# Layer 0 of a cross-attention stack: four queries and four weighted values in a row, on halves of the array

### Which function is being tuned?

```python
def _cross_attention(q_in, kv_in, wq, bq, wk, bk, wv, bv, wo, bo, bias_k, bias_v):
    qh = (q_in @ wq + bq).reshape(b, q_len, H, K)      # H = 16 heads, K = 128
    kh = (kv_in @ wk + bk).reshape(b, t, H, K)         # t = 512, D = 512
    vh = (kv_in @ wv + bv).reshape(b, t, H, K)
    kh = jnp.concatenate([kh, jnp.broadcast_to(bias_k, (b, 1, H, K))], axis=1)
    vh = jnp.concatenate([vh, jnp.broadcast_to(bias_v, (b, 1, H, K))], axis=1)
    logits = jnp.einsum('bqhk,bthk->bhqt', qh, kh) / scale
    weights = jax.nn.softmax(logits, axis=-1)
    ctx = jnp.einsum('bhqt,bthk->bqhk', weights, vh).reshape(b, q_len, H * K)
    return ctx @ wo + bo
...
    h = _layer_norm(x, ln1_scale, ln1_offset)
    x = res + _cross_attention(h, xf_1, ...)
    h = _layer_norm(x, ln2_scale, ln2_offset)
    x = res + _cross_attention(h, xf_2, ...)
    h = gelu(_layer_norm(x, ...) @ w_fc1 + b_fc1) @ w_fc2 + b_fc2
    return x + h
```

### What was edited?

For twelve of the sixteen heads of each attention, Q and A become two products each, on 64 columns of the array (by_columns, which the feed-forward parts use already). The list of steps is made quad by quad: the four queries of the next quad and the four weighted values of this one stand in one row at the quad's end. The queries, the transposed probabilities and the weighted values get four slots each. The eviction of weighted values is a step of its own, E, one for all four products to be done, and each but a quad's first waits for the one before. W comes a quad later. The last quad of each attention keeps whole products, and half a value tile is drawn ahead between its last steps (F). A fourth raw query is loaded at the start.

```diff
-QRING = 3
+QRING = 4
...
+def together(n):
+
+    return n % H0 < H0 - QH
+
+
 def _work():
+
     o = [("K", 0), ("K", 1), ("LN", 0), ("V", 0, 0), ("V", 0, 1), ("N", 0), ("V", 0, 2), ("Q", 0), ("Q", 1)]
-    for n in range(NHEAD):
-        quad, j = divmod(n, QH)
-        h = n % H0
-        more = n + 2 < NHEAD
-
-        fill = [("V", quad + 1, t) if more else ("L1V", t) for t in range(KT)]
-        if h:
-            o.append(("T", n - 1))
-        o += [("S", n), ("R", n)]
-        if h == H0 - 2:
-            o.append(fill[0])
-        if h == H0 - 1:
-            o.append(("K", n + 1) if more else fill[1])
-
-        ahead = j if quad == 0 else j - 1
-        if 0 <= ahead < KT and (quad + 1) % (H0 // QH):
-            o.append(("V", quad + 1, ahead))
-        if h < H0 - 2:
-            o.append(("K", n + 2))
-        if h:
-            o.append(("A", n - 1))
-        if h < H0 - 2:
-            o.append(("Q", n + 2))
-        if h >= 2:
-            o.append(("W", n - 2))
-        if h == H0 - 1:
-            o += [("T", n), ("W", n - 1), ("A", n)]
-            if more:
-                o += [("W", n), ("LN", 1), ("K", n + 2), fill[1], ("N", 1), fill[2], ("Q", n + 1), ("Q", n + 2)]
-            else:
-                o += [fill[2], ("W", n)]
+    W = lambda n: [("W", n)] if n >= 0 else []
+    for n in range(0, NHEAD, QH):
+        quad, h, more = n // QH, n % H0, n + QH < NHEAD
+        tiles = [("V", quad + 1, t) if more else ("L1V", t) for t in range(KT)]
+        late = h < QH
+        split = [("E", n - QH + j) for j in range(QH)] if h else []
+        o += split[:1] + [("S", n), ("S", n + 1), ("R", n), ("R", n + 1)] + split[1:]
+        o += W(n - 4 if h else -1) + [tiles[0], ("K", n + 2), ("T", n)]
+        o += ([("Q", n + 2)] if late else []) + [("K", n + 3), ("T", n + 1)]
+        o += ([("Q", n + 3)] if late else []) + W(n - 3 if h else -1)
+        o += [("S", n + 2), ("S", n + 3), ("R", n + 2), ("R", n + 3)] + W(n - 2 if h else -1)
+        if together(n):
+            o += [tiles[1], ("K", n + 4), ("T", n + 2), ("K", n + 5), ("T", n + 3)] + W(n - 1 if h else -1)
+            o += [tiles[2]] + [("Q", n + QH + j) for j in range(QH)] + [("A", n + j) for j in range(QH)]
+            continue
+        last = tiles[1] if more else tiles[2]
+        o += [("A", n), ("E", n), ("K", n + 4) if more else tiles[1], ("A", n + 1), ("E", n + 1), ("W", n - 1), ("W", n),
+              ("T", n + 2), ("W", n + 1), ("T", n + 3), ("A", n + 2), ("E", n + 2), ("F", last, 0), ("A", n + 3),
+              ("E", n + 3), ("W", n + 2), ("F", last, 1), ("W", n + 3)]
+        o += [("LN", 1), last, ("K", n + 5), ("N", 1), tiles[2], ("Q", n + 4), ("Q", n + 5)] if more else [last]
     return o
 
...
+def whole(pe, out, stationary, moving, first, last):
+    return pe.matmul(out, stationary, moving, start=first, stop=last)
...
-            q, pt = Split(l0, "q", [P, 2, SQ]), l0("pt", [KW, 2, KT, SQ])
-            p, o = l0("p", [SQ, 2, SKP]), Split(l0, "o", [P, 3, SQ])
+            q, pt = Split(l0, "q", [P, QH, SQ]), l0("pt", [KW, QH, KT, SQ])
+            p, o = l0("p", [SQ, 2, SKP]), Split(l0, "o", [P, QH, SQ])
...
-                def tile_values(u, name, t):
-                    bank_turn(pe, u)
-                    for k in range(C):
+                def tile_values(u, name, t, chunks=None):
+
+                    ahead = [w[2] for w in ORDER if w[0] == "F" and w[1] == u]
+                    chunks = range(len(ahead), C) if chunks is None else chunks
+                    if chunks[0] == 0:
+                        bank_turn(pe, u)
+                    for k in chunks:
                         if t == 0:
                             split_ready(pe, name, k)
                         mm = products(pe, unit_bank(u)[0:KW, :], key_tile(k, t), vpart(name, k * D, D), k == 0,
                                       k == C - 1)
-                    mm.then_inc(proj_done, 1)
+                    if chunks[-1] == C - 1:
+                        mm.then_inc(proj_done, 1)
+
+                def F(u, k):
+                    tile_values(u, f"V{u[1]}" if u[0] == "V" else "l1v", u[-1], [k])
...
-                        mm = pe.matmul(unit_bank(("Q", n))[:, 0:SQ], qraw[:, n % QRING, k * P:(k + 1) * P], feature(k),
-                                       start=(k == 0), stop=(k == C - 1))
+                        product = by_columns if n % H0 >= QH else whole
+                        mm = product(pe, unit_bank(("Q", n))[:, 0:SQ], qraw[:, n % QRING, k * P:(k + 1) * P], feature(k),
+                                     k == 0, k == C - 1)
...
-                    if n:
+                    if n == 0:
+                        pe.wait_ge(brow_out, 2)
+                    elif j == 0 or not together(n):
                         pe.wait_ge(o_out, n)
-                    else:
-                        pe.wait_ge(brow_out, 2)
                     for t in range(KT):
-                        mm = pe.matmul(obank[:, j * SQ:(j + 1) * SQ], v[:, quad % 2, t, j * P:(j + 1) * P],
-                                       pt[:, n % 2, t, :], start=(t == 0), stop=(t == KT - 1))
+                        product = by_columns if together(n) else whole
+                        mm = product(pe, obank[:, j * SQ:(j + 1) * SQ], v[:, quad % 2, t, j * P:(j + 1) * P],
+                                     pt[:, n % QH, t, :], t == 0, t == KT - 1)
                     mm.then_inc(a_done, 1)
...
-                def A(n):
-                    act.wait_ge(a_done, n + 1)
+                def E(n):
                     a, h, (quad, j) = str(n // H0 + 1), n % H0, divmod(n, QH)
+
+                    act.wait_ge(a_done, QH * (quad + 1) if together(n) else n + 1)
+                    if j:
+                        act.wait_ge(o_out, n)
                     if j == 0 and quad + 1 < NQUAD:
 
                         act.wait_ge(v_row, quad + 1)
                         act.dma_start(vrow[:, :], d["vrows"][quad + 1:quad + 2, :]).then_inc(vrow_loaded, 16)
-                    if n >= 3:
-                        act.wait_ge(w_done, n - 2)
-                    nc.scalar.activation(o.high[:, n % 3, :], obank[:, j * SQ:(j + 1) * SQ], ACT.Identity,
+                    if n >= QH:
+                        act.wait_ge(w_done, n - QH + 1)
+                    nc.scalar.activation(o.high[:, n % QH, :], obank[:, j * SQ:(j + 1) * SQ], ACT.Identity,
                                          bias=col("bv" + a, h)).then_inc(o_high, 1)
```

More of the change, by code:

```diff
@@ L535, in _ @@
                 load_query(2)
+                load_query(3)
                 after = {PACED[0] + 2: lambda: load_row(0), PACED[0] + 5: lambda: load_row(1), PACED[0] + 6: lambda: load_row(2),
@@ L647, in S @@
                         pe.wait_ge(exp_done, n - 1)
-                    products(pe, sbank[n % 2][0:SQ, 0:SKB], q.at(slice(None), n % 2), kT.at(slice(None), n % 2), True, True).then_inc(s_done, 1)
+                    products(pe, sbank[n % 2][0:SQ, 0:SKB], q.at(slice(None), n % QH), kT.at(slice(None), n % 2), True, True).then_inc(s_done, 1)
                 def T(n):
@@ L677, in W @@
                     split_ready(pe, f"O{quad}", j)
-                    products(pe, xbank[0:SQ, :], o.at(slice(None), n % 3), part(f"O{quad}", j, 0, D), n % H0 == 0,
+                    products(pe, xbank[0:SQ, :], o.at(slice(None), n % QH), part(f"O{quad}", j, 0, D), n % H0 == 0,
                              n % H0 == H0 - 1).then_inc(w_done, 1)
@@ L682, in _ @@
                 busy(9, xbank)
-                do = {"V": V, "K": K, "N": N, "Q": Q, "S": S, "T": T, "A": A, "W": W, "L1V": L1V}
+                do = {"V": V, "F": F, "K": K, "N": N, "Q": Q, "S": S, "T": T, "A": A, "W": W, "L1V": L1V}
                 for step in ORDER:
@@ L1001, in Q @@
                     unit_done(act, ("Q", n))
-                    if n >= 2:
-                        act.wait_ge(s_done, n - 1)
-                    nc.scalar.activation(q.high[:, n % 2, :], unit_bank(("Q", n))[:, 0:SQ], ACT.Identity,
+                    if n >= QH:
+                        act.wait_ge(s_done, n - QH + 1)
+                    nc.scalar.activation(q.high[:, n % QH, :], unit_bank(("Q", n))[:, 0:SQ], ACT.Identity,
                                          bias=qcols[:, n:n + 1]).then_inc(proj_high, 1)
@@ L1024, in T @@
                     act.wait_ge(t_done, n + 1)
-                    if n >= 2:
-                        act.wait_ge(a_done, n - 1)
-                    nc.scalar.copy(pt[:, n % 2, :, :], tbank[0:KW, 0:KT * SQ].rearrange("p (t q) -> p t q", q=SQ)
+                    if n >= QH:
+                        act.wait_ge(a_done, n - QH + 1)
+                    nc.scalar.copy(pt[:, n % QH, :, :], tbank[0:KW, 0:KT * SQ].rearrange("p (t q) -> p t q", q=SQ)
                                    ).then_inc(pt_ready, 1)
-                def A(n):
-                    act.wait_ge(a_done, n + 1)
+                def E(n):
                     a, h, (quad, j) = str(n // H0 + 1), n % H0, divmod(n, QH)
```

(17 more changed lines are left out.)

### What does the profiler show before the change?

One profiled execution on the slowest core, in us unless ns is written; L12 is line 12 of the kernel. 1 busy time (PEld: TensorE's weight loads), 2 busy tenths in 40 slices (PEclk: granted clock), 3 DMA queues, 4 the chain that ended last, 5 costly groups with the idle time before them and its releaser, 6 DMA issues.

```text
span 418.9 us, 9008 instructions; the slowest of 8 cores (416.6 to 418.9 us)
## 1 busy us (share of the span) xinstructions
PE 404.5 (97%) x3371; PEld 352.1 (84%) x3371; DVE 255.7 (61%) x566; ACT 232.8 (56%) x564; POOL 84.0 (20%) x142
## 2 busy tenths in 40 slices
PE   7999999999998999999999999999999999899897
PEld 7878999999997888989999989987767987666786
DVE  3667675666678565756666744583693672787521
ACT  4465574555567355553735753574595653798310
POOL 1702351331333032523223322001001201000000
PEclk9999999999999999999999999999999999899999
DMA  7999897454443334343333433589611399800000
GB/s 175 236 286 274 221 328 249 159 207 133 142 155 120 116 142 152 132 145 128 107 129 142 174 104 109 184 264 310 242 78 45 131 311 263 301 2 2 2 2 23
DMA packets 15547, 67.32 MB, mean 161 GB/s; under 512 B 1752, under 2 KB 2840, under 8 KB 9232
## 3 DMA queue, kind: packets, MB, share of 16 engines
q1 hardware_dynamic: 11058, 58.77, 43.7%
q10 hardware_dynamic: 4446, 7.97, 6.4%
HBM read 66.50 MB, written 0.23 MB: 159 GB/s over the span
## 4 chain that ended last, share of the span: by engine, by line
PE 88%; ACT 4%; DVE 4%; issue 1%; DMA 1%; POOL 0%; SPq 0%; ACTq 0%; DVEq 0%
PE bank_proj L251 12%; PE bank_proj L253 12%; PE bank_proj L252 12%; PE bank_proj L638 6%; PE bank_o L670 5%; PE bank_o L260 4%; PE bank_x L251 4%; PE bank_s L260 4%; PE bank_x L253 3%; PE bank_x L252 3%; PE bank_s L790 2%; PE bank_o L810 2%; PE bank_t L655 2%; PE bank_proj L773 2%; PE bank_t L790 2%; PE bank_x L819 2%
## 5 line engine op out<-in xcount | busy, mean ns | idle before, releaser
L1212 DVE TENSOR_TENSOR piece_low<-raw,piece_high 128x512 fp32r<-128x512 f32 x100 | 71.2, 735 | 12.4 <-ACT piece_high L948 12.3
L1605 POOL TENSOR_SCALAR p<-p,rinv 112x376 f32<-112x376 f32 x32 | 39.2, 1226 | 161.7 <-DVE rinv L1312 161.7
L948 ACT CAST piece_high<-raw 128x512 fp32r<-128x512 f32 x100 | 59.7, 620 | 6.9 <-DMA raw<-in_block 4.9
L251 PE MATMUL bank_proj<-ctxT_high,piece_high 128*128 128x376 f32 (+1 forms) x144 | 49.2, 342 | 0.7 <-DVE piece_low L1212 0.7
L252 PE MATMUL bank_proj<-ctxT_low,piece_high 128*128 128x376 f32 (+1 forms) x144 | 48.6, 338 | 0.0
L253 PE MATMUL bank_proj<-ctxT_high,piece_low 128*128 128x376 f32 (+1 forms) x144 | 48.6, 337 | 0.0
L251 PE MATMUL bank_proj<-vblock_high,ctxT_high 128*126 128x512 f32 (+1 forms) x120 | 46.4, 386 | 0.3 <-DVE vblock_low L1212 0.2
L253 PE MATMUL bank_proj<-vblock_high,ctxT_low 128*126 128x512 f32 (+1 forms) x120 | 45.9, 383 | 0.0
L252 PE MATMUL bank_proj<-vblock_low,ctxT_high 128*126 128x512 f32 (+1 forms) x120 | 45.8, 381 | 0.0
L986 ACT ACTIVATE kT_high<-bank_proj,cols 128x375 fp32r<-128x375 f32 x32 | 18.3, 573 | 40.2 <-PE bank_proj L253 40.2
L1212 DVE TENSOR_TENSOR vblock_low<-raw,vblock_high 128x512 fp32r<-128x512 f32 x38 | 31.2, 826 | 12.5 <-ACT vblock_high L948 12.5
(11 more groups left out here) (232 smaller groups left out, 857.1 us busy)
## 6 DMA issues: line engine op xcount, KB each, us to landing
raw<-in_block SPq DMA_DIRECT2D x32, 1024.0 KB, 6.5
qraw<-in_qw ACTq DMA_DIRECT2D x29, 256.0 KB, 3.2
raw<-in_m0up SPq DMA_DIRECT2D x4, 1024.0 KB, 5.7
raw<-in_m1up SPq DMA_DIRECT2D x4, 1024.0 KB, 8.1
raw<-in_block SPq DMA_DIRECT2D x8, 256.0 KB, 5.2
row<-in_rows SPq DMA_DIRECT2D x8, 224.0 KB, 11.0
raw<-in_l1q SPq DMA_DIRECT2D x1, 1024.0 KB, 10.4
raw<-in_l1kl SPq DMA_DIRECT2D x1, 1024.0 KB, 6.9
```

The source lines that it names most:

```text
L251: pe.matmul(out, sh, mh, start=first, stop=False)
L948: nc.scalar.copy(split_piece(u)[0], raw_piece(u)).then_inc(w_high, 1)
L1212: nc.vector.tensor_tensor(low, raw_piece(u), high, ALU.subtract).then_inc(w_split, 1)
L1605: nc.gpsimd.tensor_scalar(p[:, n % 2, 0:SKB], p[:, n % 2, 0:SKB], rinv[:, n % 2:n % 2 + 1], None, ALU.mult).then_inc(p_normed, 1)
```

### What were the times without the change?

| | |
|---|---|
| Time, median of 3 | 422.13 us (lowest 421.08) |
| Profiled execution | 420.72 us, span 418.9 us |
| TensorE (PE) busy | 404.5 us, 97% |
| Weight loads (PEld), beside PE | 352.1 us, 84% |
| VectorE (DVE) busy | 255.7 us, 61% |
| ScalarE (ACT) busy | 232.8 us, 56% |
| GpSimd (POOL) busy | 84.0 us, 20% |
| Share of PE in the chain that ended last | 88% |
| Granted TensorE clock | 0.996 to 1.000 on the eight cores |
| Layer 0's two attentions | up to some 255 us |

### What did the forecast say?

TensorE was taken to set the end, so only shorter work and new gaps counted: 422.1 - 5.2 - 0.3 + 1.5 + 1 + 1 = 420.1 us. As waits might stay hidden, it said 419.5 us, range 416.3 to 423.0.

### Faster or slower?

New time over old: 1.0268, so slower.

The changed kernel takes 432.63 us (median of 6 runs, 431.27 to 435.46) against 421.89 us before: a ratio of 1.0268, 95% interval 1.0235 to 1.0301. In some runs the cores of one die or of both had a lower granted clock and the time was longer; the ratios and the times of the experiments leave these out (without its one such run the kernel before takes 421.65 us), which leaves a single run, 432.05 us, for the kernel before with a late row, whose trace is read on its six other cores.

A forecast was written before the change was run, and what follows sets the result against it.

The forecast's parts named there:

- the sum: Whole kernel: 422.1 - 5.2 - 0.3 + 1.5 + 1 + 1 = 420.1 us, then put at 419.5 us.
- the list of what the change moves: Middle of layer 0 and the score pairs: less cover and closer steps, about 1 us lost at each.
- The other side: Key and value evictions queue behind four serial evictions; seven quads each stop TensorE 1 us: 425 us; over 2% slower, 0.03.
- The gain from the halves: Queries and weighted values of 24 of the 32 heads: 0.22 us less per head, 5.2 us less TensorE work.
- six blocks: Leaving each block of halves, four heads together, costs 0.25 us; six such blocks cost 1.5 us.
- fewer changes of format: Fewer changes between number formats give perhaps 0.3 us back.
- The waits of the new order: Moved steps: about 1 us at layer 0's second norm and 1 us at the scores; they may stay hidden.
- the second norm: Middle of layer 0: half a value tile drawn ahead takes 1.4 us of filling away; about 1 us lost.
- the scores: A score pair stands close behind its second key: 0.2 us of waiting in some quads, 1 us in all.

### Why was the prediction wrong?

The forecast was 419.5 us, with 416.3 to 423.0 as its range and 0.03 for slower by over 2%; the kernel took 432.63 us.

**The main cause was not in the sum: a 4 KB transfer that the change made late.** The step that failed is the list of what the change moves. It followed TensorE's products and the evictions of ScalarE and VectorE, and said that what those two do is hidden. It passed over GpSimd, which adds a row of bias values to the values of each quad (four heads) and scales the softmax probabilities, and over the transfer of that row, which ScalarE issues inside the eviction of weighted values. When that eviction moved behind the end of its quad, the request for the next quad's row went with it, past the point where GpSimd needs the row. On core 2 GpSimd stood until the row came, 8.36 us after it was asked for, with the scaling of the next probabilities behind it in line; TensorE stood 4.08 us and then worked for 3.7 us at a granted clock of 0.59. With the request alone put back early, the kernel took 424.45 us (ratio 1.0081 in place of 1.0268): 7.9 us of the 11.3 us loss (ratios times 421 us). With the request alone made late in the kernel before, that kernel took 432.05 us in one run, against 420.78, and the transposes waited up to 7.4 us for GpSimd. In the changed kernel the one core whose transposes hardly waited for GpSimd, 0.4 us, had the shortest span, 422.6 us against 424.8 to 430.6.

The Trainium skill, "TensorE: Matmul & The Clock Gate", section "Architectural detail: the array is 16× 32×32, not 1× 128×128", says that ScalarE and VectorE take their queues strictly in order and that GpSimd does so on each of its Q7 processors. The trace agrees: a reciprocal done at 63.20 us was used at 70.50 us, behind a row that the scaling doesn't read.

**The other side was seen at the wrong engine.** As the strongest way to a loss the prediction named evictions that queue behind weighted values, 1 us in each quad, 425 us. The queue that formed was GpSimd's, behind a transfer, and most of it fell on one quad of the first attention, where transfers fill the engines that carry them (busy share 1.00 from 60 to 69 us on core 2).

**The gain from the halves was sized right, but for one part of its cost.** Products on 64 columns of the array were put at 5.2 us saved less 1.5 us for six blocks, 3.7 us (4.0 with 0.3 us for fewer changes of format, which no run shows by itself). With the row asked for early in both, the kernel took 428.59 us with whole products and 424.45 us with halves: 4.1 us, and the second attention fell from 121.9 to 120.1 us. One block of 28 products took 0.63 us less from its first start, and 0.62 had been worked out from the kernel before. Left out was the way in: 0.33 us from the last whole product to the first half, against 0.23 to a whole one. So a block nets 0.53 us. The Trainium skill, "TensorEngine Tiling (Array Packing)", section "Key Properties", says that a change of tiling mode drains TensorE. The trace agrees at the way in, with these 0.10 us. Behind a block it shows next to nothing of that kind: the product there starts 0.26 us before its successor behind halves and 0.24 us behind whole products, against some 0.17 us in steady flow.

**The waits of the new order were sized far too small.** The prediction gave them 2 us, half of it for the second norm and half for the scores. The new order alone (row early, whole products) measured 7.7 us over the kernel before (ratio 1.0182): 2.4 us in the second attention on every core (119.5 to 121.9), the rest in the first. By terms:

- The norm lost nothing: its turn waited 0.7 us in two waits before and after.
- The scores waited for queries 2.7 us in five waits on core 2 of the changed kernel, against 0.5 us in one before; of the right kind and about twice the size given.
- Not forecast: in the last quad of each attention each weighted value waits for the eviction of the one before, 2.5 us in four waits on every core looked at.
- Not forecast: at the start a key waits for a bank. On core 2 of the changed kernel, 2.8 us; its value tile was evicted late, since VectorE stood 1.7 us for ScalarE's half of a split, and ScalarE 2.1 us for a value piece that had not landed. The change splits two such pieces ahead of that eviction where one stood there before. With the splits moved behind the transposes this wait went and the first attention fell by 2 us (median of the cores), but the second took 1.1 us longer and the total hardly moved, 423.74 against 424.45 us.

So the balance, from ratios times 421 us, taken from the kernel before to the changed one: the new order costs 7.7, the halves give back 4.3, and the late row then costs 7.9; 11.3 us in all. The terms depend on each other. With whole products in the new order, the late row costs 2.9 us (1.0252 against 1.0182), and with the row late the halves give back nothing (1.0268 against 1.0252). With whole products and the row late, the transposes of the slowest core did not wait for GpSimd at all; what it had lost stood at the start, a wait of 3.5 us and then a granted clock down to 0.73. Why the one loss takes the place of the other is not shown. The late row has an experiment in each direction. How the 7.7 us divide within an attention is only read from traces, and the part at the start stays open: the fourth query now loaded there was not tried by itself.

### What carries over to other kernels?

When a step moves in a list that several engines walk, move a finger along everything that the step issues, transfers above all, and ask for each where its consumer stands in its own queue: a request must stay ahead of the engine that waits for it by more than its landing time under load (here 5.0 to 9.0 us to its use, over the eight cores), and what queues behind that engine sets the price, not the size of the transfer. Going in and out of short products on half the array has a price of its own: 28 together gained 0.53 us, while blocks of seven, one head at a time, made the kernel 1% slower. And judge an edit by its stage: the second attention repeated within 0.1 us on nearly all cores of a kernel, where totals hid a 2 us gain behind a stall. Last, a term measured by taking one part out holds for that kernel: a late row cost 7.9, 2.9 and 11 us in three.

### What was not expected of the hardware?

- A 4 KB row took 8.36 us from its issue to its use, with 335 GB/s flowing in the last part of that time on core 2 (67 to 69 us):

```profile
67.00:69.00 2.00, 0.69 (x5) 0.39 (x3) 1.83 (x4) 1.46 (x3) 0.04 (x1) 1.00 0.92 335
```

  A later row on the same core, with 181 GB/s flowing, was in use 1.80 us after its issue. GpSimd had stood for it as well, for 12.90 us, and TensorE did not wait:

```profile
184.94 0.25 ACTq L1049 DMA_DIRECT2D vrow<-in_vrows  x1
186.74 1.28 POOL L1602 TENSOR_TENSOR v<-vrow 1x512 f32<-1x512 f32 x1 [12.90 <-DMA vrow<-in_vrows]
```

- One stall is paid twice. After the 4.08 us wait the granted clock was 0.59 for 3.7 us, and the key products came 0.32 us apart where 0.17 is usual:

```profile
73.38 0.52 PE L248 MATMUL bank_proj<-ctxT_high,piece_low 128*128 128x376 f32 x1
73.70 0.52 PE L246 MATMUL bank_proj<-ctxT_high,piece_high 128*128 128x376 f32 x1
```

- The shortest blocks of halves lost their gain whole (the kernel before with halves alone). A query in halves, standing next to a single weighted value, took 0.87 us to the next start (173.06 to 173.93), against 0.83 us on the whole array (170.48 to 171.31), though its sixteen records at 47 ns are 0.75 us.
